# Decoder layer with a product-key expert step: the last bf16 part of Z moved from TensorE and ScalarE to VectorE, and two waits of the tail reordered

### What is the reference?

```python
x = ln(x + attn(x))     # gates, values = x @ W.T + b; h = scan(sigmoid(gates) * h + tanh(values))
x = ln(x + wkv(x, ctx)) # running-max form of a decayed weighted mean, k = x, v = ctx
x = ln(x + ffn(x))

def ffn(x):
    h = silu(x @ W_up.T + b_up) @ W_down.T + b_down           # 128 wide
    q = h @ W_q.T                                             # 8 heads, 2 halves
    sim = q . keys                                            # 45 keys per half and head
    scores, idx = top_k(sim, 8)                               # per half
    sc, pk = top_k(scores_x[:, None] + scores_y[None, :], 8)  # per head, of 64 sums
    indices = (ix * NUM_KEYS + iy)[pk]                        # 64 experts per token
    z = silu((h . down_embed[indices]) * softmax(sc))
    return z @ up_embed[indices]
```

### What does the change do?

In the rounds (groups 1 to 3) the third part of Z is no longer made by a second matmul with the negative identity and a store by ScalarE: VectorE subtracts the stored second part from the PSUM bank, which has had the first part taken off, and writes the result as bf16. These eight subtractions stand in VectorE's queue between the steps of the choice. The prologue (group 0) is as before. In the tail, the first two DMA transposes no longer wait for the third quarter of the gather, the loop over ScalarE's copies is written differently but gives the same order of copies, and ScalarE takes the square root for the norm of the group before (its second sequence) before the last copies instead of behind them.

```diff
@@ -357,7 +357,8 @@
             def turn_rows(g, n):
 
                 if n < 2:
-                    sp.wait_ge(s_g, g * NQ + NQ - 1 + BASE)
+                    if not (isinstance(g, int) and g == GROUPS - 1):
+                        sp.wait_ge(s_g, g * NQ + NQ - 1 + BASE)
                     sp.wait_ge(s_ohr, g * NQ + NQ)
                 else:
                     sp.wait_ge(s_g, g * NQ + NQ + BASE)
@@ -565,7 +566,7 @@
 
             def z_step(g, i):
 
-                for part in range(3):
+                for part in range(3 if first_group(g) else 2):
                     if 0 <= i - part < NBANK:
                         z(g, i - part, part)
 
@@ -695,12 +696,12 @@
             weigh(GROUPS - 1, 1)
             turned(GROUPS - 1, 1)
             spread(GROUPS - 1, 3)
+            turned(GROUPS - 1, 2)
+            out_stats_last(GROUPS - 2, 1)
             for n in range(4, NBANK):
-                turned(GROUPS - 1, n - 2)
                 spread(GROUPS - 1, n)
-            turned(GROUPS - 1, NBANK - 2)
+                turned(GROUPS - 1, n - 1)
             turned(GROUPS - 1, NBANK - 1)
-            out_stats_last(GROUPS - 2, 1)
             store_held(GROUPS - 2, 1)
             for r in range(PAR):
                 out_stats_last(GROUPS - 1, r)
@@ -926,6 +927,13 @@
                         bT[:, n * QP:(n + 1) * QP].unsqueeze(1).broadcast_to([P, NB, QP]),
                         iota_b[:, :, :], ALU.is_equal)
                 mix_step(g, last)
+
+            def z_last(g, n):
+
+                dve.wait_ge(s_zpart[1], g * NBANK + n + 1)
+                nc.vector.tensor_tensor(Z3[:, 2, 2 * n:2 * n + 2, :].rearrange("p b t -> p (b t)"), ps_ring[n % 4][:, :],
+                                        Z3[:, 1, 2 * n:2 * n + 2, :].rearrange("p b t -> p (b t)"),
+                                        ALU.subtract).then_inc(s_zpart[2], 1)
 
             def row(g, n):
                 dve.wait_ge(s_ib[n], g * 16 + 16)
@@ -1038,13 +1046,22 @@
                 if ahead is not None:
                     scan(ahead)
                 choose1(mixers)
+                z_last(mixers, 0)
                 if ahead is not None:
                     mean(ahead, 0)
+                z_last(mixers, 1)
                 choose2(mixers)
+                z_last(mixers, 2)
+                z_last(mixers, 3)
                 choose3(mixers)
+                z_last(mixers, 4)
+                z_last(mixers, 5)
                 choose4(mixers)
                 if ahead is not None:
                     var(ahead, 0)
+                z_last(mixers, 6)
+                z_last(mixers, 7)
+                if ahead is not None:
                     wkv1(ahead)
                 row(mixers, 0)
                 row(mixers, 1)
@@ -1221,7 +1238,7 @@
 
                 if i < NBANK:
                     z(g, i)
-                for part in range(2):
+                for part in range(2 if first_group(g) else 1):
                     if 0 <= i - 1 - part < NBANK:
                         z_rest(g, i - 1 - part, part)
 
```

### What did one profiled run look like?

How to read it: one execution, slowest core, us unless ns; L and a number is a source line. 1 busy time by engine, 2 the same in 40 slices (tenths; PEclk the granted TensorE clock), 3 DMA queues, 4 the chain that set the end, 5 groups by cost and what they waited for, 6 DMA issues and landing times.

```text
span 406.3 us, 13032 instructions
## 1 busy us (share of the span) xinstructions
PE 348.9 (86%) x5693; PEld 300.2 (74%) x5700; DVE 285.1 (70%) x957; ACT 174.3 (43%) x332; POOL 16.8 (4%) x26
## 2 busy tenths in 40 slices
PE   7758964978999969999999799999979999476695
PEld 7647843668877759899887698988767899465495
DVE  2497679977492999998967999989699266224001
ACT  2354453822133678801527887015368713023400
POOL 8003010030000000000000000000000000000000
PEclk9969995995559999999999999999999999658689
DMA  7910000090499001905970019069800820919000
GB/s 257 342 66 27 27 1 2 3 407 12 85 178 182 4 26 44 378 3 87 215 171 3 0 31 390 5 111 198 137 3 2 318 103 16 208 36 176 15 2 26
DMA packets 76968, 43.62 MB, mean 107 GB/s; under 512 B 68976, under 2 KB 74096, under 8 KB 74608
## 3 DMA queue, kind: packets, MB, share of 16 engines
q1 hardware_dynamic: 75504, 42.00, 40.7%
q10 hardware_dynamic: 1408, 0.80, 0.6%
HBM read 24.83 MB, written 1.18 MB: 64 GB/s over the span
## 4 chain that ended last, share of the span: by engine, by line
PE 60%; DVE 20%; ACT 8%; DMA 5%; issue 5%; SPq 1%; POOL 1%; POOLq 0%; DVEq 0%
PE bank L1121 40%; PE bank L1312 8%; PE bank L1242 6%; DVE sidx L853 5%; ACT Z L563 4%; DVE sval L848 3%; DVE wcol L968 2%; PE bank L1293 2%; DMA oh_row<-oh_row 2%; DMA oh_rowT<-oh_row 2%; PE bank L1216 2%; DVE rstd L756 1%; SPq L365 1%; PE bank L1308 1%; ACT A L597 1%
## 5 line engine op out<-in xcount | busy, mean ns | idle before, releaser
L1121 PEld LDWEIGHTS bank<-Z,oh_row 128*64 128x64 bf16 x3072 | 67.8, 130 | 10.8 <-issue 10.8
L1121 PE MATMUL bank<-Z,oh_row 128*64 128x16 bf16 x3072 | 71.0, 207 | 3.4 <-issue 2.8
L563 ACT CAST Z<-bank 128x512 bf16<-128x512 f32 x96 | 50.0, 605 | 7.7 <-PE bank L1121 6.7
L1121 PE MATMUL bank<-hT,deT 128*128 128x256 f32 x128 | 37.7, 422 | 11.6 <-DVE sidx L853 11.4
L1121 PEld LDWEIGHTS bank<-hT,deT 128*128 128x128 f32 x128 | 31.8, 306 | 16.2 <-issue 11.1
L968 DVE TENSOR_TENSOR wcol<-oh_col,w 64x1536 bf16<-64x1536 bf16 x32 | 30.4, 951 | 17.0 <-PE bank L1121 16.5
L1312 PE MATMUL bank<-ue,A 128*128 128x256 f32 x160 | 40.0, 403 | 0.0
L1312 PEld LDWEIGHTS bank<-ue,A 128*128 128x128 f32 x160 | 37.8, 309 | 1.5
L1121 PE MATMUL bank<-aa,wup 128*128 128x256 f32 x128 | 31.8, 409 | 0.6 <-DVE aa L758 0.5
L593 ACT COPY AT<-bank 128x512 f32<-128x512 f32 x32 | 18.8, 589 | 28.8 <-PE bank L1121 28.0
L1121 PEld LDWEIGHTS bank<-aa,wup 128*128 128x128 f32 x128 | 26.0, 206 | 5.1 <-issue 0.9
(11 more groups left out here) (163 smaller groups left out, 520.9 us busy)
## 6 DMA issues: line engine op xcount, KB each, us to landing
oh_row<-a_scratch SPq DMA_DIRECT2D x16, 1024.0 KB, 8.2
ue<-up_embed SPq DMA_DIRECT2D x1, 2048.0 KB, 11.4
xT<-xT_in SPq DMA_DIRECT2D x4, 256.0 KB, 2.8
vT<-ctxT_in SPq DMA_DIRECT2D x4, 256.0 KB, 4.0
wup<-W_upT SPq DMA_DIRECT2D x1, 1024.0 KB, 7.8
deT<-down_embed_T SPq DMA_DIRECT2D x1, 1024.0 KB, 7.4
wa<-attn_WT SPq DMA_DIRECT2D x1, 512.0 KB, 4.1
wdn<-W_downT SPq DMA_DIRECT2D x1, 512.0 KB, 8.0
```

The lines of the kernel that those rows point to most:

```text
L563: nc.scalar.copy(Z3[:, part, 2 * n:2 * n + 2, :].rearrange("p b t -> p (b t)"), ps_ring[n % 4][:, :]).then_inc(s_zpart[part], 1)
L1121: return nc.tensor.matmul(out_, lhsT, rhs, start=start, stop=stop)
```

### How fast was the old version?

| | us |
|---|---|
| median of 3 | 408.87 |
| lowest, highest | 408.84, 410.43 |
| the profiled execution, its time | 407.8 |
| its span in the trace | 406.3 |

### Faster or slower?

Slower: a run takes 9.6% more time than it did.

The changed kernel takes 447.26 us (446.54 to 448.71, 4 runs) against 408.86 us of the kernel before: 1.096 times the time before, 95% interval 1.088 to 1.104. It is 38 us slower. The profiled execution took 448.7 us and spans 446.3 us.

What follows compares the result with a forecast made beforehand. It took each round's stretch as set by ScalarE's chain of Z stores and VectorE's gapless queue up to the compare. Rounds +10, +10 and +5 us, tail -9 us, on 408.86 us: 425 us predicted, range 414 to 431.

Steps and rivals of the forecast that it cites:

- VectorE has no slack before the gather's compare, so the subtractions go onto the path: VectorE before each round's one-hot compare: 0.4 us slack in one round; eight subtractions of 0.69 us add 5.5 us.
- VectorE waits for ScalarE's parts of Z about 4.5 us in each of the first two rounds: VectorE's subtractions in rounds 1 and 2: waits for the first part and behind ScalarE's Sqrt table load, about 4.5 us.
- Both together put the gathers off by 10, 10 and 5 us: Gathers of the three rounds: subtractions plus waits start them about 10, 10 and 5 us later, together +25 us.
- The tail gives back 9 us: After the rounds: the transposes' 6.85 us wait for the gather goes, earlier square root saves 2.5 us; -9 us.
- Gathers behind the new waits may lose 1 us: Gathers after TensorE's new idle times: its clock falls after such idleness, so they may lose 1 us.

Runs made afterwards that it cites:

- the work alone: Kernel before plus eight unused VectorE subtractions per round that wait for no engine, TensorE's waits behind them filled with 512-column bf16 matmuls: 417.2 us, ratio 1.026.
- the changed kernel with the clock restored: Changed kernel with TensorE's waits in each round filled by bf16 matmuls of 512 columns (31, 27 and 31): 425.0 us, 1.046 times the time before.
- the partial filling: Changed kernel with unread fp32 128x128 matmuls (24, 19, 23) in TensorE's waits: 423.5, 425.6 and 428.6 us; the profiled execution took 447.1 us.

### Why was the prediction wrong?

It forecast 425 us (414 to 431); 447 us were measured. The direction was right, and the delays of the gathers and the gain of the tail came out near their forecasts, in part because errors inside them cancelled. One term, the price of TensorE's clock, was wrong by far.

The main cause of the miss: TensorE's granted clock is at 0.50 instead of 1.00 through most or part of the three gathers that follow the new waits. With only the waits filled, by matmuls that nobody reads, the kernel takes 425.0 us instead of 447.3.

1. **VectorE has no slack before the gather's compare, so the subtractions go onto the path: held.** They take 0.69 us each, as read from a subtraction of the same shape, but follow one another every 0.6 us, so a round's eight cost about 4.9 us and not 5.5. VectorE had 0.4 us to spare in the first round. (The forecast calls the round whose compare starts at 166.83 us the second; it is the first, and the sum is the same.) With the same work added to the kernel before and TensorE's waits filled so that the clock stays up, the time rises from 407.2 to 417.2 us; in the trace the way to each gather is 4.3 us longer.

2. **VectorE waits for ScalarE's parts of Z about 4.5 us in each of the first two rounds: right in size, by luck.** The trace shows 5.4 us. The two waits that were foreseen, for the first part and behind the Sqrt table load, are 0.9 and 1.75 us, 2.7 and not 4.5. Two more were not foreseen: 0.9 us before the fourth subtraction, and 1.9 us before the last two. There ScalarE's next Z store stands in its queue behind an addition to x1 that waits for VectorE's own norm, which in turn now comes after six of the subtractions; the same order leaves TensorE idle for 6.5 us. In the third round about 2 us were forecast (row numbers 7.5 us later, 5.5 of them work) and 4.2 measured; there only six of the subtractions stand ahead of the row numbers, which came 8.0 us later. In total VectorE is idle 15.1 us before the 24 subtractions, and 13.9 us with TensorE's waits filled by 512-column matmuls.

3. **Both together put the gathers off by 10, 10 and 5 us: held.** The traces show 10.5, 10.1 and 5.9 us, and with TensorE's waits filled by 512-column matmuls 9.9, 11.5 and 6.1. How much of this is work and how much waits is known only by difference: the work alone made 10.0 us, or 12.9 us in its trace.

4. **The tail gives back 9 us: held as a sum, with an effect beside it that was not foreseen.** Alone the tail's edits give 8.0 us (399.4 against 407.35; executions from 395.1 to 403.9). Behind the last gather they save 15 us in the trace, but the transposes, issued earlier, run beside that gather, and the first six of its eight blocks take 24.9 us instead of 19.8. In the changed kernel with the clock restored the tail is 12.6 us shorter and the gather as long as before.

5. **"Gathers behind the new waits may lose 1 us" by TensorE's clock: this is the step that failed.** It was priced at 1 us and left out of the sum, and measured 22.3 us. TensorE's granted clock falls from 1.00 to 0.50 (from 2.4 to 1.2 GHz) around the idle time before each gather and stays down through most of the first two and part of the third: the three gathers last 37.7, 33.4 and 26.9 us at a mean clock of 0.51, 0.61 and 0.73, where they had lasted 24.9, 24.7 and 19.8 us at 1.00. With the waits kept about as long as they were but filled with matmuls that nobody reads, the gathers were back at 24.8, 24.8 and 19.7 us at 1.00, and the kernel took 425.0 instead of 447.3 us. That is more than half of the 40.0 us by which it is slower than the kernel before (407.2 us beside these runs). The gathers alone grew by 28.6 us; part of that came back in the tail, which took 47.0 us behind the slow gather and 49.5 us behind the fast one; that the longer gather hides more of the transposes would explain it, and is not shown.

The page titled "TensorE: Matmul & The Clock Gate" of the Trainium skill, part 1, puts it as "the default state is throttled, and activity releases the throttle". The traces here agree in part: 0.50 behind the waits and 1.00 where they are filled, but also 0.50 for over 30 us in which TensorE is shown busy without a gap. There the measurement decides.

That the kernel with its waits filled takes 425.0 us, the forecast's very number, is luck to this degree: its own trace has 27.5 us of delays and 12.6 us from the tail, where 25 and 9 were forecast.

The page of the profile before had evidence. In its 40 slices the clock stands at 5 around the gather of group 0, while the later gathers, whose start follows TensorE's work without a gap, have 9s. Windows of that gather in the kernel before (us, TensorE busy (count), granted clock, DMA share, GB/s):

```profile
80.00:90.00 10.00, 8.63 (x188) 0.97 0.86 355
...
98.00:110.00 12.00, 12.00 (x339) 0.50 0.22 42
```

TensorE had stood idle 0.3, 0.6 and 0.4 us in the seven us before it and 2.8 us inside it; the clock fell about 3 us after its start, and stayed at 0.50 from 90 to 118 us. A block of 96 matmuls took 2.73 us there and 2.04 us in the later gathers. The prediction read the 5s and 6s of the tail and put 1 us on them, with no row behind that figure. It had to price the whole stage behind the wait at the lower clock: the three gathers last 69.4 us together, and 1.34 times that, the ratio of these two block lengths, is 23 us more, an estimate from rows of the kernel before alone.

What remains open: why the clock comes back when it does. In the changed kernel it returned at about 216 us in the first of the three gathers, at about 308 us in the second, and within 12 us in the third, where it fell once more at about 390 us, behind an idle time of 0.6 us.

### What carries over to other kernels?

Moving work from two engines to a third is paid by the position in the third's queue: eight subtractions of VectorE just ahead of the step that releases TensorE made the way to each gather 4.3 us longer, and with the waits for their new producers 6 to 11 us. When a change makes TensorE wait in front of a long stage, price the stage twice, at the clock it had and at the lower one; here that second term, 22.3 us, was nearly as large as the delays of 26.5 us themselves. Two kernels that differ only in matmuls put into a wait separate the delay from the clock.

### What did the hardware show that was not expected?

- Short idle times were enough. With eight subtractions added to VectorE in the kernel before, TensorE had waits of 1.6, 0.6 and 2.1 us within 8 us; the clock was 1.00 up to 175 us and 0.50 from there on, after the gather had already begun. With 1.1 and 1.3 us left by the partial filling, one execution fell to 0.50 at 181 us and took 447.1 us, and three took 423.5 to 428.6 us: the same program came out either way.
- The clock also came back while TensorE had almost nothing to do, and a fully busy TensorE did not bring it back soon. In the changed kernel it was 0.50 from 169 to 175 us, 1.00 from 176 to 178 us, in which TensorE ran no matmul, and 0.50 again from 179 us. From 182 us on TensorE is shown busy without a gap, and the clock stayed at 0.50 for over 30 us (a busy TensorE in the trace need not be one at its peak):

```profile
174.00:178.00 4.00, 1.24 (x4) 0.85 1.01 426
178.00:182.00 4.00, 3.06 (x97) 0.57 0.25 104
182.00:186.00 4.00, 4.00 (x94) 0.50 0.01 4
...
214.00:218.00 4.00, 4.00 (x85) 0.73 1.17 217
```

- The lower clock costs different work differently: 96 matmuls of 16 columns went from 2.04 to 2.73 us (1.34 times), eight fp32 ones of 256 columns from 1.95 to 3.62 us (1.86 times).
